# A graph-transformer layer: 128-edge steps, one-pass float32r record selection, a zeroed accumulator and four scatter semaphores

### Which function is being tuned?

```python
xn = _layernorm(x, axis=-1)                       # x: 8192 x 512
x = x + gnn(xn, W, src, dst, edge_weight) + mix(xn[None], ...)[0]
x = x + ffn(_layernorm(x, axis=-1)[None], ...)[0]
...
def gnn(x, weight, row, col, vals):               # 139264 edges
    h = jnp.einsum('nf,ef->ne', x, weight)
    return jax.ops.segment_sum(vals[:, None] * h[col], row, num_segments=8192)
...
# mix: linear attention over 8 heads, then @ w_proj + b_proj
# ffn: two shared experts and the two best of eight routed experts, FF = 256, exact gelu
```

### Which lines change?

Five things change together. Steps hold 128 edges rather than 256, so there are 1152 steps with one gather, one one-hot matrix, one matmul and one addition each, and the ring of gathered rows has 12 slots rather than 9 and 2. The records are selected with float32r matmuls; the weight is split into a high part and a rest. `y` starts from zeros, written by ScalarE and VectorE, and `x` is loaded tile by tile beside the queries; the bias goes into the projection. In `routed_stage` the GpSimd loop is unrolled, its copies of indices are dropped, scatters have four semaphores and four may be outstanding inside an expert, and the other engines take their work in another order. Semaphores of the first two stages are cleared and freed, with a barrier of all engines.

```diff
-STEPS = 19
+STEPS = 36
-GRING = 9
-GATHERS = GRING + 2
+GRING = 12
...
 # edges_stage
-                    for lo in range(0, COLS, 512):
-                        hi = min(lo + 512, COLS)
-                        for g in range(GROUPS):
-                            r = P if g < FULL else REST
-                            last = nc.tensor.matmul(big[:, lo:hi], raw[0:r, g, :, a], pick[0:r, g, lo:hi],
-                                                    start=(g == 0), stop=(g == GROUPS - 1))
+                for table, out, planes in ((0, low, (0,)), (1, high, (1,)), (2, low, (3, 2))):
...
+                    for lo in range(0, ALL_STEPS, 512):
+                        hi = min(lo + 512, ALL_STEPS)
+                        for a in planes:
+                            for g in range(GROUPS):
+                                r = P if g < FULL else REST
+                                last = nc.tensor.matmul(out[:, lo:hi], plane[0:r, a, g, :], pick[0:r, g, lo:hi],
+                                                        start=(a == planes[0] and g == 0), stop=(a == planes[-1] and g == GROUPS - 1))
...
 # nodes_stage
-                for c in range(8):
-                    w = TILES // 8
-                    sp.dma_start(y[:, c * w:(c + 1) * w, :], x3[:, c * w:(c + 1) * w, :]).then_inc(S["n_x"], 16)
+                    sp.dma_start(xs[:, a % 2, :], x4[blk, :, a, :].rearrange("o p d -> p (o d)")).then_inc(S["n_xt"][a % 2], 16)
...
+                for c in range(8, 16):
+                    w = TILES // 16
+                    nc.vector.memset(y[:, c * w:(c + 1) * w, :], 0.0).then_inc(S["n_zero"], 1)
...
-                            nc.vector.tensor_tensor(y[:, t, :], y[:, t, :], sums[:, bank(s), :], ALU.add).then_inc(S["n_y"], 1)
+                            nc.vector.tensor_tensor(y[:, t, :], y[:, t, :], sums[:, s % ARING, :], ALU.add).then_inc(S["n_y"], 1)
...
-                            for h in range(2):
...
-                                ins = nc.tensor.matmul(sums[:, bank(s), :], onehot[:, bank(s), h, :], rows[:, slot, :],
-                                                       start=(h == 0), stop=(h == 1))
+                            pe.wait_ge(S["gath"][s % GRING], (n * (STEPS // GRING) + s // GRING + 1) * 16)
+                            ins = nc.tensor.matmul(sums[:, s % ARING, :], onehot[:, s % ARING, :], rows[:, s % GRING, :],
+                                                   start=True, stop=True)
...
 # routed_stage, GpSimd
-                    nc.gpsimd.tensor_copy(idx[:, slot, :], T.ids[:, bass.ds(j, 1), :].rearrange("p o i -> p (o i)")).then_inc(S["s_idx"], 1)
...
-                        pool.wait_ge(S["s_sc"][half], 16 * before)
-                        turn = pool.value_load(T.changed[0:1, bass.ds(k, 1)], min_val=0, max_val=1)
-                        wait_apart(pool, S["pool_passed"], S["s_sc"][1 - half], (before - 1 + half) * 16 + turn * 16)
+                        turn = pool.value_load(T.changed[0:1, k:k + 1], min_val=0, max_val=16)
+                        for back in range(1, min(k, 3) + 1):
+                            older = (k - back) // 4 * 16
+                            pool.wait_ge(S["s_sc"][(k - back) % 4], turn + older if older else 16)
...
+                for j in range(SLOT_TILES + LAG):
+                    if j < SLOT_TILES:
+                        fetch(j)
...
 # routed_stage, VectorE: the sums of a tile leave one turn later
+                    if not (isinstance(j, int) and j < 2):
+                        sums_out(j - 2, u + 2, expert(j - 2))
+                    if not (isinstance(j, int) and j == LAST):
+                        rows_low(j + 1, u + 1)
                     if not (isinstance(j, int) and j == 0):
                         h_low(j - 1, u + 3)
...
-                    if not (isinstance(j, int) and j == 0):
-                        sums_out(j - 1, u + 3, before)
```

More of the change, by code:

```diff
@@ L59 @@
 EPS = 1e-5
-GRING = 9
-GATHERS = GRING + 2
+GRING = 12
 ARING = 6
-BANKS = ARING + 1
-assert (STEPS - 1) % ARING == 0 and (CHUNKS - 2) % GRING == 0
+assert STEPS % ARING == 0 and STEPS % GRING == 0
 def wait_apart(eng, passed, sem, value):
@@ L343, in edges_stage @@
         pidx = sb("pidx", [P, 1])
-        pick = sb("pick", [P, GROUPS, COLS])
+        pick = sb("pick", [P, GROUPS, ALL_STEPS], F32R)
+        plane = sb("plane", [P, 4, GROUPS, P], F32R)
         base = sb("base", [P, ALL_STEPS])
         tile_f = sb("tile_f", [1, ALL_STEPS])
-        big = pb("big", [P, 3 * 512])
-        wide = pb("wide", [P, 4 * 512])
+        wide = pb("wide", [P, 6 * 512])
+        low, high = wide[:, 0:3 * 512], wide[:, 3 * 512:6 * 512]
+        parts = ((slice(0, P), slice(0, FULL)), (slice(0, REST), slice(FULL, GROUPS)))
         small = pb("small", [P, 512])
@@ L367, in _ @@
                                         pattern=[[1, TILES]], channel_multiplier=-1).then_inc(S["consts"], 1)
+                for i, (p, g) in enumerate(parts):
+                    pool.wait_ge(S["d_high"], i + 1)
+                    nc.gpsimd.tensor_tensor(plane[p, 3, g, :], raw[p, g, :, 2], plane[p, 2, g, :].bitcast(F32), ALU.subtract).then_inc(S["d_plane"], 1)
+            @block.scalar
+            def _(act):
+                act.wait_ge(S["d_load"], 32)
+                for p, g in parts:
+                    nc.scalar.copy(plane[p, 2, g, :], raw[p, g, :, 2]).then_inc(S["d_high"], 1)
             @block.vector
@@ L396, in _ @@
                 nc.vector.tensor_scalar(past[:, :], step_f[0:TILES, :], cum[:, 0:1], None, ALU.is_ge).then_inc(S["d_dv2"], 1)
+                dve.wait_ge(S["d_load"], 32)
+                for a in range(2):
+                    for p, g in parts:
+                        nc.vector.tensor_scalar(plane[p, a, g, :], raw[p, g, :, a], -MID, None, ALU.add).then_inc(S["d_plane"], 1)
                 dve.wait_ge(S["d_pe"], 2)
-                link(nc.vector.tensor_scalar(base[:, :], wide[:, 0:ALL_STEPS], float(P), None, ALU.mult))
@@ L403, in _ @@
+                link(nc.vector.tensor_scalar(chunk[:, :], chunk[:, :], 0.0, float(ROWS - 1), ALU.max, ALU.min))
+                link(nc.vector.tensor_scalar(tile_f[:, :], low[0:1, 0:ALL_STEPS], float(TILES - 1), None, ALU.min))
                 nc.vector.tensor_copy(T.tile_of[:, :], tile_f[:, :])
-                nc.vector.tensor_scalar(row_of[:, :, 0], chunk[:, :], 2.0, None, ALU.mult)
-                link(nc.vector.tensor_scalar(row_of[:, :, 1], chunk[:, :], 2.0, 1.0, ALU.mult, ALU.add))
-                rows = row_of[:, :, :].rearrange("p s h -> p (s h)")
@@ L407, in _ @@
                 for g in range(GROUPS):
-                    nc.vector.tensor_scalar(pick[:, g, :], rows, float(g * P), pidx[:, 0:1], ALU.subtract,
+                    nc.vector.tensor_scalar(pick[:, g, :], chunk[:, :], float(g * P), pidx[:, 0:1], ALU.subtract,
                                             ALU.is_equal).then_inc(S["d_pick"], 1)
-                dstw = T.dst_w[:, :].rearrange("p (t x c) -> p t x c", x=2, c=CHUNKS)
+                dstw = T.dst_w[:, :].rearrange("p (t x c) -> p t x c", x=2, c=STEPS)
@@ L414, in _ @@
                 dve.wait_ge(S["d_tab"], 1)
-                link(nc.vector.tensor_copy(row_of[:, :, :].rearrange("p s h -> p (s h)"), big[:, 0:COLS]))
-                nc.vector.sem_inc(S["d_tfree"], 1)
-                for h in range(2):
-                    link(nc.vector.tensor_tensor(row_of[:, :, h], row_of[:, :, h], base[:, :], ALU.subtract))
-                nc.vector.tensor_copy(dstw[:, :, 0, :], rows.rearrange("p (t c) -> p t c", c=CHUNKS))
+                nc.vector.tensor_tensor(dstw[:, :, 0, :], low[:, 0:ALL_STEPS].rearrange("p (t c) -> p t c", c=STEPS),
+                                        base[:, :].rearrange("p (t c) -> p t c", c=STEPS), ALU.subtract).then_inc(S["d_tfree"], 1)
@@ L432, in _ @@
                 pe.wait_ge(S["d_dv2"], 1)
-                for lhs, off in ((ones[0:TILES, :], 0), (delta_w[:, :], 1024)):
+                for lhs, off in ((ones[0:TILES, :], 0), (delta_w[:, :], 1536)):
                     for lo in range(0, ALL_STEPS, 512):
@@ L765, in context_stage @@
         inv = sb("inv", [P, K])
+        bias = sb("bias_c", [P, D])
+        part = sb("bias_8", [P, D])
         ctxT = sb("ctxT", [P, K, P])
@@ L811, in nodes_stage @@
         att = sb("att", [P, D])
[L812 to L817, removed]
+        xs = sb("xs", [P, 2, D])
+        idx = sb("idx", [P, 2, STEPS], I32)
+        dw = sb("dw", [P, 2, 2 * STEPS])
+        rows = sb("rows", [P, GRING, D])
+        onehot = sb("onehot", [P, ARING, P])
+        sums = pb("sums", [P, ARING, 512])
         o_ps = pb("o_ps", [P, 512])
@@ L858, in _ @@
                         n = it * 2 + u
-                        nc.gpsimd.tensor_copy(idx[:, u, :], T.src_t[:, bass.ds(n * CHUNKS, CHUNKS)]).then_inc(S["n_idx"], 1)
+                        nc.gpsimd.tensor_copy(idx[:, u, :], T.src_t[:, bass.ds(n * STEPS, STEPS)]).then_inc(S["n_idx"], 1)
```

(104 more changed lines are left out.)

109 lines of the change are left out of this document (35 added, 74 removed).

### What does the profiler show before the change?

The page is one execution under the profiler, slowest core; times in us unless marked ns, Lnnn a source line. Parts: engine busy times, 40 slices in busy tenths (PEclk is TensorE's granted clock), DMA queues, the critical chain, the costliest instruction groups (busy, mean ns, idle before and its releaser), DMA issues. The chain is left out here.

```text
span 4690.8 us, 52753 instructions
## 1 busy us (share of the span) xinstructions
PE 3949.6 (84%) x12283; PEld 1911.7 (41%) x12284; DVE 2341.5 (50%) x5095; ACT 627.2 (13%) x1106; POOL 2688.3 (57%) x2828
## 2 busy tenths in 40 slices
PE   4869998978888459999999999999799994888886
PEld 2124444444444223333333333333455552666665
DVE  7874543434444125555555555555444447655554
ACT  5001111111111000000000000000111111244443
POOL 0667777777777327777777777777000003355654
PEclk7569998989998779999999999999899997999999
DMA  0011111111111057777777777777211112366665
GB/s 17 5 65 55 38 46 37 46 37 46 37 46 37 24 213 215 216 216 213 216 215 216 216 211 216 215 214 214 85 58 57 56 63 108 68 113 113 113 113 94
DMA packets 266620, 537.62 MB, mean 115 GB/s; under 512 B 75159, under 2 KB 112791, under 8 KB 264190
## 3 DMA queue, kind: packets, MB, share of 16 engines
q0 software_dynamic: 162560, 392.46, 31.8%
q1 hardware_dynamic: 103934, 143.94, 8.9%
HBM read 431.11 MB, written 105.11 MB: 114 GB/s over the span
## 5 line engine op out<-in xcount | busy, mean ns | idle before, releaser
L868 POOL DMA_INDIRECT rows<-h_dram,idx x1216 | 1164.6, 958 | 436.9 <-issue 285.1
L952 PE MATMUL sums<-rows,onehot 128*128 128x512 f32 x2432 | 1219.6, 621 | 185.5 <-DMA rows<-h_dram,idx 135.3
L541 POOL DMA_INDIRECT recs_dram<-rec,place_i x960 | 933.3, 972 | 306.7 <-issue 306.6
L952 PEld LDWEIGHTS sums<-rows,onehot 128*128 128x128 f32 x2432 | 404.8, 189 | 989.9 <-DMA rows<-h_dram,idx 450.9
L903 DVE TENSOR_TENSOR y<-y,sums 128x512 f32 x608 | 416.7, 685 | 689.0 <-PE sums L952 682.2
L885 DVE TENSOR_SCALAR onehot<-iota_f,dw 128x128 f32<-128x128 f32 x1226 | 369.8, 359 | 0.0
L1036 POOL TENSOR_TENSOR rstd<-mv,half 128x4 f32<-128x4 f32 x16 | 16.1, 1009 | 521.2 <-DVE mv L1057 521.2
L1465 POOL DMA_INDIRECT out<-w,idx_r x136 | 216.7, 1593 | 153.9 <-DMA out<-w,idx_r 133.1
L1043 ACT ACTIVATE pr<-logit 128x32 f32<-128x32 f32 x16 | 3.7, 229 | 2082.2 <-DVE logit L1087 2082.2
L1169 PE MATMUL up<-tT,w 128*128 128x512 f32 x512 | 253.7, 659 | 0.0
L1181 PE MATMUL down<-mix,hT 128*128 128x512 f32 x512 | 231.4, 596 | 5.9 <-ACT hT L1048 5.9
(11 more groups left out here) (287 smaller groups left out, 4848.6 us busy)
## 6 DMA issues: line engine op xcount, KB each, us to landing
rows<-h_dram,idx POOLq DMA_INDIRECT x1216, 3.7
xin<-in_x SPq DMA_DIRECT2D x18, 1024.0 KB, 8.7
recs_dram<-rec,place_i POOLq DMA_INDIRECT x1088
qT_sb<-qT_dram SPq DMA_DIRECT2D x65, 256.0 KB, 4.2
qT_dram<-qT SPq DMA_DIRECT2D x16, 1024.0 KB, 3.9
h_dram<-h_sb SPq DMA_DIRECT2D x16, 1024.0 KB, 5.3
y<-in_x SPq DMA_DIRECT2D x8, 2048.0 KB, 22.5
yn_dram<-dst_w SPq DMA_DIRECT2D x64, 256.0 KB, 2.1
```

What stands on the lines that cost most here:

```text
L541: pool.indirect_dma_start(out=A["recs"][:, :], out_offset=bass.IndirectOffsetOnAxis(ap=T.place[:, c:c + 1], axis=0), in_=T.rec[:, c, :], i ...
L868: pool.indirect_dma_start(out=rows[:, slot, :], out_offset=None, in_=A["h"][:, :], in_offset=bass.IndirectOffsetOnAxis(ap=idx[:, u, c:c + ...
L952: ins = nc.tensor.matmul(sums[:, bank(s), :], onehot[:, bank(s), h, :], rows[:, slot, :], start=(h == 0), stop=(h == 1))
```

### How fast was the old version?

| | before |
|---|---|
| median of 3 runs | 4704.23 us (4698.85 to 4706.06) |
| profiled execution: its time, span | 4692.52 us, 4690.8 us |
| mean granted TensorE clock (share of full) | 0.921 |
| PE busy | 3949.6 us (84%) |
| DVE (VectorE) busy | 2341.5 us (50%) |
| ACT (ScalarE) busy | 627.2 us (13%) |
| POOL (GpSimd) busy | 2688.3 us (57%) |
| moved by DMA | 537.62 MB |

### Did it help?

Faster: a run takes 4.3% less time than it did.

The changed kernel takes 4503.19 us (median of 4 runs, 4500.71 to 4505.42) where the kernel before takes 4704.49 us in the same comparison: a ratio of 0.9574, 95% interval 0.9557 to 0.9591, about 200 us less. Its profiled execution took 4500.71 us, with a span of 4499.0 us against 4690.8 us.

A forecast was written before the change was run, and what follows sets the result against it. Each of four places had its own limit, VectorE needing about 1.28 us an edge step. 4704 - 45 (steps) - 50 (x) - 30 (selection) - 70 (routed tiles) + 5 (clearing, barrier) = about 4515 us, between 4430 and 4610.

The forecast's parts named there:

- The steady steps: Edge steps: 1152 steps take about 1480 to 1530 us where 1216 gathers took about 1555; 45 us less taken.
- The wait for x: Ahead of the edge steps, 16.8 MB of x must land; without that, less about 20 us for zeros, about 50 us go.
- The selection: Selecting the records on PE: one pass instead of two instructions, four planes rather than three, saves about 30 us after splits.
- The routed tiles: Routed tiles: PE mostly waits for older scatters; four outstanding should give 0.5 us a tile, 70 us of 136 tiles.
- The clearing of semaphores and the barrier: Clearing semaphores and the barrier of all engines: claimed to cost some 5 us.
- The strongest way to the other side: VectorE in edge steps: register loads and waits of 0.45 us each make 1740 us, kernel near 4745; slower given 0.07.

### Why was the prediction right, and which of its reasons were not?

**The main cause.** The changed kernel (4503.2 us against 4704.5) is faster mostly because GpSimd, which issues one gather every 1.26 us in both kernels, has less to do: 64 gathers fewer in the edge steps (put back alone, the kernel took 4579.4 us, 82 us more) and a shorter program among the routed tiles (the old one put back alone, 4545.2 us, 48 us more), in which the copies of indices are what costs (put back alone, 4564.9 us, 68 us more). Next to that the steps no longer wait for the whole of x (with that load put back alone, 4540.6 us, 46 us more), and the selection of the records takes 27 us of PE rather than 64.5. By the lengths of the stages in the two traces the steady steps gave 66 us, the wait for x 44, the selection 35 and the routed tiles 53. The selection and the clearing of semaphores were not put back alone; their sizes are differences of the two traces. What a kernel took more or less is told here by its ratio to the kernel before, run beside it at 4695 to 4699 us.

4515 us was predicted, 4503 measured. That the sum came so near is in part luck: the edge steps gave 21 us more than was said and the routed tiles 17 us less, each for another reason than the one given. The single steps:

**The steady steps: right in sign, 45 us predicted, 66 measured; the step that failed is the limit.** The prediction named VectorE as the limit, at 1.28 us a step (its terms, 1.06 and 0.2, add up to 1.26), with a register load and waits of 0.2 us at each step, and took a gather's issue at 0.23 us, the mean of the idle time that the page calls issue. The 0.2 us was nearly right, about 0.15. In the changed trace VectorE takes 0.90 us from one matrix to the next in the first turn, which stands outside the loop (the first four lines), and 1.05 us inside the loop, where the addition starts 0.44 rather than 0.29 us after its matrix (the four lines after the dots); 611 of the 1151 distances between additions are 1.05 us:

```profile
1746.15 0.34 DVE L887 TENSOR_SCALAR onehot<-iota_f,dw 128x128 f32<-128x128 f32 x1
1746.44 0.69 DVE L906 TENSOR_TENSOR y<-y,sums 128x512 f32 x1
1747.05 0.34 DVE L887 TENSOR_SCALAR onehot<-iota_f,dw 128x128 f32<-128x128 f32 x1
1747.34 0.69 DVE L906 TENSOR_TENSOR y<-y,sums 128x512 f32 x1
...
2401.98 0.34 DVE L887 TENSOR_SCALAR onehot<-iota_f,dw 128x128 f32<-128x128 f32 x1
2402.42 0.69 DVE L906 TENSOR_TENSOR y<-y,sums 128x512 f32 x1
2403.03 0.34 DVE L887 TENSOR_SCALAR onehot<-iota_f,dw 128x128 f32<-128x128 f32 x1
2403.47 0.69 DVE L906 TENSOR_TENSOR y<-y,sums 128x512 f32 x1
```

What the prediction had wrong is GpSimd's turn: 1.26 us from gather to gather, of which 0.30 us is a gap that no wait explains, not 0.96 and 0.23. It held VectorE's 1.28 us against a pace of 1.29 us a gather (1.28 by the traces) without saying that GpSimd sets that pace by itself. With a copy of indices for every 36 gathers GpSimd's turn makes the 1.29 us a step that were measured, above the 1.25 to 1.26 us at which the other engines walk when GpSimd is freed. Each gather put back cost a full turn, 1.28 us. That the steps were near the estimate all the same has a reason: with half of the gathers left out the kernel gained only 41 us, since that is all the distance to the next limit. VectorE had lost its slack, as the prediction feared; it had not become the limit.

The gathers' record on GpSimd is no measure of the transfer. Gathers of 4 KB rows rather than 2 KB took 0.951 us of GpSimd each, against 0.967, and 5.2 us from issue to landing against 3.7 us. The Trainium skill says so of such transfers (Perfetto Trace Analysis, section DMA Instruction — SWDGE (GPSIMD)): the profiler's end is where the last descriptor has been written, not where the data have moved. The trace agrees, with these two numbers: the record kept its length, the landing did not.

**The wait for x: 50 us predicted, 44 measured.** The mechanism was right. Before, the first addition stood 63.9 us after the stage's start, of which VectorE waited 59.7 us for x; after, 20.0 us, most of it the zeroing (eight fills of 1.76 us on VectorE). With the load of x put back alone it stood at 60.1 us.

**The selection: 30 us predicted, 35 measured.** The mechanism was right. The prediction took the PE time from a stretch that ends 18 us before the selection does. Over the whole selection PE needed 64.5 us before, for 27 sums over 1216 columns at a granted clock of 0.94, which is 1.01 us for 512 columns; after, 27.05 us for 36 over 1152 columns at 0.91, 0.33 us for 512 columns: a third, near the full clock of 2.4 GHz in both. The splits into planes, about 2 to 3 us on each of three engines, mostly ran beside the first small matmuls. The Trainium skill counts four passes through the array for true FP32 (FP8 and Floating Point Precision, section TensorE Precision Notes). With one pass for float32r the time would by that page be a quarter, an estimate; the measured third decides.

**The routed tiles: 70 us predicted, 53 measured; the reason failed.** The step was: PE idles because a scatter waits for older ones, so four outstanding scatters give the time back. With only two outstanding the changed kernel took 4501.7 us, 7 us more by its ratio, which is not told apart from nothing, and its routed stage 612.2 rather than 610.4 us. What gave the time was GpSimd's shorter turn, and then the new order of the other engines: with the old order alone the kernel took 4524.5 us, 28 us more, with the old GpSimd program alone 4545.2 us, 48 us more. The chain of waits before was led by scatters (23.2% of the stretch from 4060 to 4360 us). This fits GpSimd's turn of 4.5 us being about as long as a scatter's way to memory (4.7 us median from issue to landing): the latest event ahead of a scatter is then the landing of the one before it. Two runs bear it out: with the copies of indices put back and four scatters allowed, scatters lead the chain with 82.9%; with two allowed and no copies none stands in it. In the changed kernel the chain in that stretch is led by PE and holds no scatter either (shares by line):

```profile
by line: PE down_r L1605 38.3%; ACT rT L1538 14.1%; issue 12.7%; PE tr_r L1577 12.3%; DVE rT L1486 7.9%; DVEq L1497 7.5%; DVE hT_r L1492 7.1%
```

**The clearing of semaphores and the barrier: 5 us predicted, under 1 measured.** From the issue of the last scatter of records to the next stage's first transfer 7.9 us passed before and 8.6 us after. The stages ahead of it, whose code is the same, took 4.4 us longer; their 960 scatters on GpSimd took 976 ns each rather than 972 ns, which is most of it. Why was not tried.

**The strongest way to the other side** was a register load with waits of 0.45 us at each step on VectorE. It did not come: about 0.15 us was lost inside the loop. What VectorE also lost is a stop at each turn of its loop, 81 us in 14 turns, while GpSimd went on issuing.

### What carries over to other kernels?

An engine that issues indirect transfers can be the limit at 75% busy, as GpSimd was here: read its starts in the order of time, and if they are evenly spaced with the same small gap whatever the others do, count instructions, not bytes, and look for work that can be taken off it, small copies first (136 of them cost 68 us here). A wait that the profile puts down to a transfer shows which event came last, not what would have to be faster; allowing more transfers in flight is worth a cheap test before it is believed. When a loop is balanced, taking away the slowest engine's work gives only the distance to the next one: half of the gathers were worth 41 us, while 64 more cost 82.

### What did the runs show of the hardware that was not expected?

- An indirect gather of 128 rows took GpSimd 0.95 to 0.97 us, with rows of 2 KB and of 4 KB alike. With 2 KB it came every 1.26 us; with 4 KB most waited for PE, and those at the start of the steps, which waited for nothing, came every 1.26 us too. An indirect scatter that adds to memory took 1.59 us of GpSimd.
- A copy of 128x2 integers on GpSimd took 0.18 us at the start of the routed tiles, and 0.78 us behind a scatter, beside whose record it stands; the gather that reads it began 0.83 us after its end, against 0.30 us after an instruction that it does not depend on.
- VectorE stood still 5.8 us on average at a turn of its loop over 72 steps (81.4 us in 14 turns), and 2.7 us before the change (38.3 us in 14 turns), where the loop held half as many additions; what it waits for there the profile doesn't show, and it wasn't tried.
